# Graph-attention kernel: slots of two batches, projections of 512 columns, and layer 0's output transposed by DMA block moves and VectorE

**Trace summary.** One profiled execution on the slowest core, in us unless ns is written; L12 is line 12 of the kernel. 1 busy time (PEld: TensorE's weight loads), 2 busy tenths in 40 slices (PEclk: granted clock), 3 DMA queues, 4 the chain that ended last, 5 costly groups with the idle time before them and its releaser, 6 DMA issues.

```text
span 1003.7 us, 22330 instructions
## 1 busy us (share of the span) xinstructions
PE 984.0 (98%) x6766; PEld 977.5 (97%) x6766; DVE 846.3 (84%) x2328; ACT 484.0 (48%) x1007; POOL 407.6 (41%) x557
## 2 busy tenths in 40 slices
PE   7999999999999999999999999999999999999994
PEld 7999999999999999999999999999999999999994
DVE  4888888888988889888888888889888898888877
ACT  4544535454463544545445454544635445354542
POOL 2335244352533525344352533525345252442523
PEclk8999999999999999999999999999999999999996
DMA  8602305032140411405023050321404123050000
GB/s 211 134 9 53 84 6 130 0 73 63 24 112 0 91 45 37 99 0 120 16 53 83 14 122 0 81 55 33 103 0 101 35 40 96 1 122 12 31 33 31
DMA packets 197854, 59.05 MB, mean 59 GB/s; under 512 B 170448, under 2 KB 197840, under 8 KB 197840
## 3 DMA queue, kind: packets, MB, share of 16 engines
q1 hardware_dynamic: 195728, 57.89, 24.7%
q10 hardware_dynamic: 2112, 0.98, 0.4%
HBM read 46.27 MB, written 12.58 MB: 59 GB/s over the span
## 4 chain that ended last, share of the span: by engine, by line
PE 97%; DVE 1%; issue 1%; DMA 1%; ACT 0%; POOLq 0%; SPq 0%; POOL 0%; DVEq 0%; ACTq 0%
PE proj L395 41%; PE proj L408 20%; PE score L419 20%; PE ctx_ps L443 14%; PE ctx_ps L374 1%; PE tr L374 1%; DMA x_tiles<-in_x 1%; DVE p_full L683 0%; DVE wt_lo L633 0%; DVE masked L673 0%; DVE pt_hi L689 0%; DVE ht_lo L655 0%; ACT ht_hi L502 0%; DVE x_t L638 0%; DVE pt_lo L693 0%
## 5 line engine op out<-in xcount | busy, mean ns | idle before, releaser
L515 ACT CAST g_hi<-proj 128x512 fp32r<-128x512 f32 x192 | 111.9, 583 | 200.4 <-PE proj L395 200.4
L660 DVE TENSOR_TENSOR g_lo<-proj,g_hi 128x512 fp32r<-128x512 f32 x192 | 131.3, 684 | 75.7 <-ACT g_hi L515 75.7
L888 POOL TENSOR_TENSOR hl_lo<-hl_full,hl_hi 128x384 fp32r<-128x384 f32 x128 | 119.9, 957 | 128.4 <-DVE ht_lo L655 127.0
L395 PE MATMUL proj<-ht_hi,wr_hi 128*128 128x256 f32 x576 | 162.5, 282 | 3.9 <-ACT wr_hi L489 3.9
L873 POOL TENSOR_TENSOR std<-moments,half 128x1 f32<-128x1 f32 x128 | 70.0, 547 | 231.4 <-DVE moments L705 229.8
L395 PE MATMUL proj<-ht_hi,wr_lo 128*128 128x256 f32 x576 | 162.8, 283 | 0.0
L395 PE MATMUL proj<-ht_lo,wl_hi 128*128 128x256 f32 x576 | 162.5, 282 | 0.0
L395 PE MATMUL proj<-ht_hi,wl_hi 128*128 128x256 f32 x576 | 162.2, 282 | 0.0
L395 PE MATMUL proj<-ht_lo,wr_hi 128*128 128x256 f32 x576 | 162.2, 282 | 0.0
L395 PE MATMUL proj<-ht_hi,wl_lo 128*128 128x256 f32 x576 | 162.1, 281 | 0.0
L408 PE MATMUL proj<-wt_hi,ht_hi 128*128 128x384 f32 x384 | 132.8, 346 | 0.0
(11 more groups left out here) (93 smaller groups left out, 2349.5 us busy)
## 6 DMA issues: line engine op xcount, KB each, us to landing
x_res<-in_x SPq DMA_DIRECT2D x32, 384.0 KB, 3.0
x_tiles<-in_x SPq DMA_DIRECT2D x126, 96.0 KB, 2.9
out<-y SPq DMA_DIRECT2D x31, 384.0 KB, 2.5
adj_tiles<-in_adj SPq DMA_DIRECT2D x128, 64.0 KB, 2.5
adj_stage<-in_adj SPq DMA_DIRECT2D x32, 256.0 KB, 3.1
w_stage<-in_L_gnn_W_right SPq DMA_DIRECT2D x2, 576.0 KB, 6.2
w_stage<-in_L_gnn_W_lin SPq DMA_DIRECT2D x2, 576.0 KB, 6.2
w_stage<-in_L_gnn_W_left ACTq DMA_DIRECT2D x1, 576.0 KB, 8.5
```

What stands on the lines that cost most here:

```text
L395: last = nc.tensor.matmul(proj[c][:, at:at + S], w[a][:, s.layer, k, c * P:(c + 1) * P], ht[b][:, s.parity, k, :], start=(k == 0 and n == ...
L515: nc.scalar.copy(g["hi"][:, c, :], proj[c][:, :]).then_inc(g_hi_ready, 1)
L660: nc.vector.tensor_tensor(g["lo"][:, c, :], proj[c][:, :], g["hi"][:, c, :].bitcast(F32), ALU.subtract).then_inc(g_lo_ready, 1)
L888: nc.gpsimd.tensor_tensor(hl["lo"][:, s.parity, i, 0:H], hl_full[:, i, :], hl["hi"][:, s.parity, i, 0:H].bitcast(F32), ALU.subtract).then_ ...
```

**Old kernel.**

| what | value |
|---|---|
| median of three runs | 1005.57 us |
| the profiled execution's own span | 1003.7 us |
| PE busy | 984.0 us (98%), 6766 matmuls and transposes |
| share of PE on the chain that ended last | 97% |
| DVE busy | 846.3 us (84%) |
| ACT, POOL busy | 484.0 us, 407.6 us |
| granted TensorE clock | full (1.00) from 478 to 538 us |
| proj 256-column matmuls, share of the chain | 41% |
| z transposes on PE (ctx_ps and tr, L374), share of the chain | 1% and 1% |
| DVE g_lo, 512 columns | 684 ns each, 192 of them |
| DVE masked, 384 columns, and its 128-column add | 551 ns and 474 ns, 128 each |
| DVE stats of the context, 384 columns; bias add | 547 ns and 545 ns, 128 each |
| DVE p_full, pt_hi, pt_lo, 256 columns | 425, 303, 428 ns, 128 each |
| DVE block transpose of x, 768 columns; of adj, 128 | 965 ns, 32; 278 ns, 128 |
| DVE ht_lo from x, and from h_full, 256 columns | 779 ns and 416 ns, 96 each |
| DVE output: centring, statistics, variance, shift | 614, 547, 352, 547 ns, 64, 64, 32, 32 of them |

**Computes.**

```
B, S, H, L = (32, 256, 384, 2)          # float32 throughout
for l in range(L):
    m_left  = einsum('bsh,oh->bso', h, W_left[l]);  m_right = einsum('bsh,oh->bso', h, W_right[l])
    u_left  = einsum('bih,bjh->bij', h, m_left) / sqrt(H)
    u_right = einsum('bih,bjh->bij', h, m_right) / sqrt(H)
    u = u_left * adj_tri + u_left * diag_mask + u_right * swapaxes(adj_tri, 1, 2)
    delta_exp_u = exp(u) * adj
    attention = delta_exp_u / (sum(delta_exp_u, axis=2, keepdims=True) + 1e-10)
    h_lin = einsum('bsh,oh->bso', h, W_lin[l]) + b_lin[l]
    h = relu(layer_norm(matmul(attention, h_lin), ln_a[l], ln_b[l]))   # std with ddof=1, eps 1e-3
return layernorm(x + h)                  # eps 1e-5
```

**Change tried.** A slot now holds two batches of one layer: 32 slots, in the order batches 0 and 1 layer 0, batches 2 and 3 layer 0, then the same for layer 1. A projection has 512 columns, both batches side by side, 54 matmuls for two batches in six groups that pass through three banks in turn; linear, scores and context keep their widths and counts for a batch. Layer 0's output is no longer transposed on TensorE: ScalarE writes z into `zy` in an order of 128-column blocks, 16 DMAs a batch move 32x32 blocks into `tiles`, and VectorE's block transpose of 768 elements finishes it, as for x; bias, scale and relu are then applied by ScalarE from SBUF. The output work of layer 1 lies all in the next slot. z and the output y share the buffer `zy`, and several VectorE operations of two blocks are joined into one.

Of the lines taken out only TensorE's transposes of z are shown; the new functions stand whole.

```diff
+        def z_tiles(v, quarter, m):
+            to = tiles[quarter * TILE:(quarter + 1) * TILE, v].rearrange("r k s -> r (k s)")
+            to = to.rearrange("r (b m c) -> r b m c", m=QUARTERS, c=TILE)
+            of = zy[m * TILE:(m + 1) * TILE, v].rearrange("r n h -> r (n h)")
+            of = of.rearrange("r (b q c) -> r b q c", q=QUARTERS, c=TILE)
+            return to[:, :, m, :], of[:, :, quarter, :]
+        def z_rows(v, i):
+            flat = zy[:, v].rearrange("p n h -> p (n h)")
+            return flat.rearrange("p (k i q) -> p i k q", i=NS, q=P)[:, i]
...
         def _(sp):
+            def move_z(s, v):
+                ahead(sp, s.done(PAIR, v - 1), s.shift(-2).done_layer(UNITS, (v + 1) * NS))
+                sp.wait_ge(h_t_ready, s.done(PAIR, v - 1))
+                sp.wait_ge(normed_ready, s.shift(-2).done_layer(UNITS, (v + 1) * NS))
                 for quarter in range(QUARTERS):
+                    for m in range(QUARTERS):
+                        sp.dma_start(*z_tiles(v, quarter, m)).then_inc(z_moved[v], 16)
...
+            def slot(s, at_start, at_end):
+                prev, nxt, after = s.shift(-1), s.shift(1), s.shift(2)
+                more = not (s.fixed and s.quad == QUADS - 1 and s.layer == 1)
+                if s.phase == 0:
+                    for v in range(PAIR):
+                        load_adj(nxt, v)
+                        if not at_start:
+                            store(prev, v)
+                        load_residual(after, v)
+                elif s.phase == 1:
+                    for v in range(PAIR):
+                        move_z(nxt, v)
+                elif s.phase == 2:
+                    for v in range(PAIR):
+                        move_z(nxt, v)
+                    if more:
+                        for v in range(PAIR):
+                            load_adj(after, v)
+                        for v in range(PAIR):
+                            fill_x(after, v)
+                else:
+                    for v in range(PAIR):
+                        if more:
+                            fill_x(after, v)
+                        store(prev, v)
+                        load_residual(s, v)
...
         def _(pe):
-            def transpose_z(s):
-                pe.wait_ge(normed_ready, s.done_batch(NS, NS))
-                pe.wait_ge(h_full_ready, s.done_batch(NH, 1 - NH))
-                        last = nc.tensor.transpose(tr_bank[k][:, i * P:(i + 1) * P],
-                                                   z[:, i, k * P:(k + 1) * P], ident[:, :])
-                    last.then_inc(transposed, 1)
+            def project(s, n, at_start):
+                c, side = n // 2, n % 2
+                w = (wr, wl)[side]
+                if n < BANKS:
+                    pe.wait_ge(hl_full_ready, s.done(UNITS, n - 2 if n else 0))
+                else:
+                    pe.wait_ge(g_lo_ready, s.done(GROUPS, n - BANKS + 1))
+                if n == 0:
+                    pe.wait_ge(ht_hi_ready, s.done(PAIR * NH, PAIR * NH))
+                    pe.wait_ge(ht_lo_ready, s.done(PAIR, PAIR))
                 for k in range(NH):
+                    for a, b in PASSES:
+                        if c == 0 and (a, b) != ("hi", "lo"):
+                            part_ready = w_hi_ready if a == "hi" else w_lo_ready
+                            if at_start:
+                                pe.wait_ge(part_ready, side * NH + k + 1)
+                            elif k == 0:
+                                pe.wait_ge(part_ready, (2 * s.layer + side + 1) * NH)
+                        last = nc.tensor.matmul(proj[n % BANKS][:, :], w[a][:, s.layer, k, c * P:(c + 1) * P],
+                                                ht[b][:, s.stream, k, :],
+                                                start=(k == 0 and a == b), stop=(k == NH - 1 and b == "lo"))
+                last.then_inc(g_done, 1)
...
+            def context(s, v):
+                before = s if v else s.shift(-1)
+                pe.wait_ge(hl_lo_ready, s.done(UNITS, (v + 1) * NS))
+                if v or not (s.fixed and s.quad == 0 and s.phase == 0):
+                    taken = normed_ready if before.layer == 0 else centred_ready
+                    pe.wait_ge(taken, before.done_layer(UNITS, NS if v else UNITS))
+                    pe.wait_ge(sum_ready, s.done(PAIR, v))
+                pe.wait_ge(p_lo_ready, s.done(PAIR, v + 1))
+                for i in range(NS):
+                    for j in range(NS):
+                        for a, b in PASSES:
+                            wide = HL if b == "hi" else H
+                            last = nc.tensor.matmul(ctx_ps[:, i, 0:wide], pt[a][:, v, j, i * P:(i + 1) * P],
+                                                    hl[b][:, v, j, 0:wide],
+                                                    start=(j == 0 and a == b), stop=(j == NS - 1 and b == "lo"))
+                    last.then_inc(ctx_done, 1)
...
+            def slot(s, at_start, at_end):
+                prev = s.shift(-1)
+                if s.fixed and s.quad == 0 and s.phase == 1:
+                    pe.wait_ge(wt_lo_ready, L * NH)
+                if not at_start:
+                    context(prev, 0)
+                project(s, 0, at_start)
+                project(s, 1, at_start)
+                if at_start:
+                    transpose_lin(0)
+                else:
+                    context(prev, 1)
+                for n in range(2, GROUPS):
+                    project(s, n, at_start)
+                for v in range(PAIR):
                     for i in range(NS):
+                        linear(s, v, i)
+                    for j in range(NS):
+                        scores(s, v, j)
+                    if at_start and v == 0:
+                        transpose_lin(1)
...
         def _(act):
+            def take_h(s, v, blocks=range(NH)):
+                at = slice(v * S, (v + 1) * S)
+                act.wait_ge(h_t_ready, s.done(PAIR, v + 1))
+                act.wait_ge(score_done, s.done(UNITS, -UNITS))
                 for k in blocks:
                     if s.layer == 0:
+                        nc.scalar.copy(ht["hi"][:, s.stream, k, at], h_t[:, v, k, :]).then_inc(ht_hi_ready, 1)
                     else:
+                        nc.scalar.activation(ht["hi"][:, s.stream, k, at], h_t[:, v, k, :], ACT.Relu,
+                                             bias=c_col[:, k:k + 1], scale=a_col[:, k:k + 1]).then_inc(ht_hi_ready, 1)
+                        nc.scalar.activation(h_t[:, v, k, :], h_t[:, v, k, :], ACT.Relu, bias=c_col[:, k:k + 1],
                                              scale=a_col[:, k:k + 1]).then_inc(h_full_ready, 1)
...
+            def normalise(s, v):
+                act.wait_ge(shift_ready, s.done_layer(PAIR, v + 1))
+                if s.stream == 0:
+                    act.wait_ge(stored[v], s.done_layer(16, 0))
+                else:
+                    act.wait_ge(z_moved[v], s.done_layer(16 * QUARTERS * QUARTERS, 0))
+                for i in range(NS):
+                    nc.scalar.activation(z_rows(v, i), ctx_ps[:, i, 0:H].rearrange("p (k q) -> p k q", q=P), ACT.Identity,
+                                         bias=shift[:, v, i:i + 1],
+                                         scale=inv_std[:, v, i:i + 1]).then_inc(normed_ready, 1)
...
         def _(dve):
+            def transpose_h(s, v):
+                if s.layer == 0:
+                    dve.wait_ge(x_loaded[v], s.done_layer(16 * QUARTERS, 16 * QUARTERS))
+                else:
+                    dve.wait_ge(z_moved[v], s.done_layer(16 * QUARTERS * QUARTERS, 16 * QUARTERS * QUARTERS))
+                nc.vector.transpose(h_t[:, v].rearrange("p k s -> p (k s)"),
+                                    tiles[:, v].rearrange("p k s -> p (k s)")).then_inc(h_t_ready, 1)
...
+            def split_h(s, v):
+                at = slice(v * S, (v + 1) * S)
+                dve.wait_ge(ht_hi_ready, s.done(PAIR * NH, (v + 1) * NH))
+                if s.layer == 1:
+                    dve.wait_ge(h_full_ready, s.done_layer(PAIR * NH, (v + 1) * NH))
+                nc.vector.tensor_tensor(ht["lo"][:, s.stream, :, at], h_t[:, v],
+                                        ht["hi"][:, s.stream, :, at].bitcast(F32),
+                                        ALU.subtract).then_inc(ht_lo_ready, 1)
+            def split_g(s, n):
+                c, side = n // 2, n % 2
+                at = slice(side * S, (side + 1) * S)
+                dve.wait_ge(g_hi_ready, s.done(GROUPS, n + 1))
+                nc.vector.tensor_tensor(g["lo"][:, c, :, at],
+                                        proj[n % BANKS][:, :].rearrange("p (v s) -> p v s", v=PAIR),
+                                        g["hi"][:, c, :, at].bitcast(F32), ALU.subtract).then_inc(g_lo_ready, 1)
...
+            def weigh(s, v):
+                dve.wait_ge(exp_ready, s.done(UNITS, (v + 1) * NS))
```

(206 more changed lines are left out.)

776 lines of the change are left out of this document (313 added, 463 removed).

**Effect.** The kernel now needs 18.4% more time.

The kernel after the change takes 1190.15 us (median of 4 runs, 1189.23 to 1193.12) against 1005.67 us for the kernel before on the same chip: the ratio is 1.184, with an interval of 1.182 to 1.185. It is 184 us slower where 982 us was forecast.

The account below looks back on a forecast made before the run. TensorE was taken to bound the kernel, busy all 60.00 us of 60.00. 40 us leave it, 5 us are given back at start and tail, giving 970 us without waits; 12 us of waiting give 982 us, from 966 to 1002.

Parts of the forecast that it names:

- The DMA moves of z have several microseconds of slack against landings of 2.9 us.: Layer 0's z moves before VectorE's transpose: several microseconds of slack claimed against landings of 2.9 us.
- TensorE waits 12 us in all, at most about 30.: In the 16 heavy slots, those behind layer 1: 0.75 us of TensorE waiting each, 12 us, at worst about 30 us.
- VectorE's load of 28 to 30 us: Slots whose predecessor is layer 1: about 28 to 30 us of VectorE work against some 29.2 us of TensorE.
- The work removed from TensorE: Wider projections save 17 us and dropped z transposes 23 us: together 40 us leave TensorE.
- The way to the other side: VectorE's backlog of two heavy slots in a row stalls TensorE over 4.5 us a turn: 1010 us; slower 0.10.

**Why the prediction was wrong.**

The 184 us have two parts of about the same size. The first, and the largest single cause, is that the transposition of layer 0's output became 512 small DMAs on one queue, and the slot waits for the last of them. SyncE takes 0.65 us to issue each, 32 in a slot, 20.8 us in a row from the first batch's normalised z to the last block; such slots take 37 and 41 us where TensorE's own work is 29.4 us. Against 1190.2 us, the kernel took 1103.4 us with 4 DMAs a batch instead of 16 for the same bytes and packets (the exchange of blocks between partition groups left out), 1100.8 us with no moves, and still 1183.1 us with a third of the bytes in all 16. So the issues are worth 87 to 89 us and the traffic little. The second part, 95 us, is there even without a single move, and comes from the wide slots, the slots of two batches: their contexts wait for one shared buffer, and their loop costs VectorE 3 us at each turn. With the second context two groups later, and with the loop written out, the kernel without moves took 31.9 and 33.8 us less.

Point by point:

- **"The DMA moves of z have several microseconds of slack against landings of 2.9 us." This is the step that failed first.** The landing was sized (it measured 1.9 us) and the issue was not: the slack has no working behind it, and the moves got no term in the sum. Each issue holds the queue 0.6 us, and 32 of them stand between ScalarE's z and VectorE's transpose. The trace of the kernel before had the same cost in view, a median of 587 ns for each quarter of x, but there a batch had 11 DMAs in all, and their issues are 0% of the chain. The Trainium skill, page "Perfetto Trace Analysis", section "Optimizing DMA Performance", names this case: bound on the sequencer, with the issuing engine's track solid in DMA slices; the trace agrees, 20.8 us of them. It says there that large descriptors are what matters; here the packets stayed at 128 bytes, a quarter of the issues gave 87 us, and the measurement decides.
- **TensorE waits 12 us in all, at most about 30.** This step failed too. TensorE waited far more even with no moves, and it was not where the forecast put it. The forecast looked for waits in the slots behind layer 1, from VectorE's load of 28 to 30 us. VectorE had 27.8 us there, just under that, and with no moves these slots ran in 30.6 and 32.2 us, 1.2 and 2.8 us over TensorE's own 29.4: 32 us in 8 turns, not 12. But the slots behind layer 0, where VectorE has least work, ran in 33.1 and 37.2 us and lost 11.4 us a turn, 91 us in all. These 32 and 91 us, less the 31 us of work that TensorE was spared (below), make 92 of the 95 us. What was missed is a chain, not a load. The pair's two contexts share one PSUM buffer, and the second comes 4.2 us of projections after the first. Between them have to lie the weighing of the other batch, statistics, deviation, shift and normalising, one after another on three engines. TensorE stood 3 to 5 us for it in 15 of the 16 such slots (59 us in all). Its products after a wait of 5.0 us ran slowly: twelve of the context took 3.99 us instead of 2.13, and the granted clock in that stretch was 0.50, the lower of its two levels (1.2 GHz), where it had been 1.00 before the wait. Putting the second context two groups later took 32 us off, 1100.8 to 1069.0 us.
- **The loop's turn was not in the sum at all.** VectorE stands still for about 3 us at a turn of the wide loop (17.4 us in six gaps with the moves, 21.4 us in seven without), and the kernel before shows no such gap. With the loop written out and no moves the time fell by 33.8 us, from 1100.8 to 1067.0 (one run), and the gaps were gone. These gaps lie ahead of the chain above, so their cost is part of the 91 us and not a third part beside them.
- **The work removed from TensorE was about right in kind and too high in size.** The six transposes a batch are gone, 23 us as forecast. A projection of 512 columns costs 0.233 us and not 0.228: in the trace of the kernel after thirteen of them lie between 535.74 and 538.77 us. Against two of 256 columns at 0.119 us that is 0.005 us a pair and 8 us in all, not 17. A slot with no waits is 29.4 us (contexts 2 x 2.13, projections 12.6, linear parts and scores 12.5), so a turn of four such slots is 117.6 us against 121.5 before for the same four batches: TensorE's own work fell by some 31 us, and not 40.
- **The way to the other side was named as VectorE's backlog in heavy slots, 1010 us.** It exists, at 32 us in 16 slots, and is not what made the kernel slower.

What stays open: the 33.8 us of the loop and the 31.9 us of the later context were each measured alone on the kernel without moves, and not together. If they added up, 1035 us would be left, still 29 us above the kernel before. The slots would put this down to 32 us in the slots with most VectorE work and some 25 us left in those behind layer 0, less the 31 us that TensorE was spared, 26 us in all; this is worked out from the trace and not tested by a run. With the moves in, the loop wasn't written out, so what its turn is worth there is open. The exchange of blocks between partition groups, left out with 4 DMAs a batch, wasn't tried apart from the number of issues either.

**What to carry to other kernels.**

Count DMA issues as work of the queue that issues them. Take their number in the stretch, times 0.65 us in this kernel, and add the landing and what reads it; compare that with the length of the stage, not with the landing of one DMA. When two units of work are joined into one slot, list each buffer that both use, and for each the whole chain from its last write to its release, every engine with its place in its own order; the slack is what the bound engine has to do in between, and joining shrinks it even where every engine has less to do. VectorE was busy 84% of the time before and 66% after, and neither figure tells anything of such a chain.

**What the runs showed of the hardware that was not expected.**

- An issue of SyncE took about the same time at every size seen here: median 597 ns for 8 KB and 606 ns for 24 KB over 32 partitions, 658 ns for 96 KB of z over all 128, 582 ns for 96 KB of x. With the moves at a third of their size the kernel still took 1183.1 us.
- A turn of a loop costs nothing visible in one kernel (15 turns, 7 packets on the instruction queue q14) and 3 us on VectorE in the other (7 turns, 43 packets); with that loop written out 38 packets came on q14 and VectorE had no gap.
- The cost of 128 more columns is not constant: a product took 0.119, 0.173 and 0.233 us at 256, 384 and 512 columns, so they cost 0.054 us and then 0.060 us.
- The two losses in a slot with moves did not add up: with the moves in, the second context two groups later gave nothing (1189.4 us, one run, against 1190.2); with them out, 32 us.
